# One stage of an eight-layer kernel: spread scores loaded in four parts, and GpSimd's split released earlier

### Which function is being tuned?

```python
sim = jnp.einsum('pbnhd,pkhd->pbnhk', q, pk_keys)
scores, idx = jax.lax.top_k(sim, PK_TOPK)                 # 16 of 64 on each side
...
score = scores[0][..., :, None] + scores[1][..., None, :]
final_scores, pk_idx = jax.lax.top_k(score, FINAL_TOPK)   # 16 of 256
final_scores = jax.nn.softmax(final_scores, axis=-1)
...
k = jnp.einsum('bnhk,bnhkd->bnhd', kv_scores, keys_table[ind])
v = jnp.einsum('bnhk,bnhkd->bnhd', kv_scores, values_table[ind])
...                                                       # causal attention with k, v, then Wo
```

### Which lines change?

Two things are changed. The reads into `mov_e` are cut by pairs of the eight groups: 16 transfers instead of 4, all of the first pair ahead of the second, with a semaphore for each pair; `find_e` waits for one pair at chunks 0, 8, 16 and 24 instead of for all of them at chunk 0. And GpSimd's `split` no longer waits for VectorE's ranks of the same item (`ranked`), only for the softmax's normaliser and for the turns of the item before.

```diff
@@ spread_scores
                 sp.wait_ge(block_kept, 4 * m + 3)
+                sp.sem_inc(waited_s, 1)
+                for pair in range(4):
+                    reach(sp, spread[pair], 64 * m)
+                    sp.sem_inc(waited_s, 1)
...
-                for half in range(2):
-                    sp.dma_start(mov_e[b % 2][0:96, :, half, :],
-                                 firsts[half].rearrange("a i t -> (a i) t").unsqueeze(1).to_broadcast([96, 8, TK])) \
-                        .then_inc(spread, 16)
-                    sp.dma_start(mov_e[b % 2][96:120, :, half, :], seconds.rearrange("g a x t -> (a x) g t")) \
-                        .then_inc(spread, 16)
+                for pair in range(4):
+                    two = slice(2 * pair, 2 * pair + 2)
+                    for half in range(2):
+                        sp.dma_start(mov_e[b % 2][0:96, two, half, :],
+                                     firsts[half].rearrange("a i t -> (a i) t").unsqueeze(1)
+                                     .to_broadcast([96, 2, TK])).then_inc(spread[pair], 16)
+                        sp.dma_start(mov_e[b % 2][96:120, two, half, :],
+                                     seconds[two].rearrange("g a x t -> (a x) g t")).then_inc(spread[pair], 16)
@@ split
                 pool.wait_ge(z_ready, m + 1)
                 reach(pool, block_made, 4 * m)
-                pool.wait_ge(ranked, m + 1)
@@ find_e
-                if c == 0:
-                    pe.wait_ge(spread, 64 * m + 64)
+                if c % 8 == 0:
+                    pe.wait_ge(spread[c // 8], 64 * m + 64)
```

More of the change, by code:

```diff
@@ L1413, in memory_attention @@
         wq_in, wo_in = s.sem("wq_in"), s.sem("wo_in")
-        scattered, spread = s.sem("scattered"), s.sem("spread")
+        scattered, spread = s.sem("scattered"), [s.sem(f"spread{p}") for p in range(4)]
         e_made, d_made, exped, masked, used = (s.sem(n) for n in ("e_made", "d_made", "exped", "masked", "used"))
-        waited_v, waited_t, waited_p = s.sem("waited_v"), s.sem("waited_t"), s.sem("waited_p")
+        waited_v, waited_t, waited_p, waited_s = (s.sem(f"waited_{n}") for n in "vtps")
         sims_made, sims_kept, chosen, z_ready = (s.sem(n) for n in ("sims_made", "sims_kept", "chosen", "z_ready"))
```

### What did one profiled run look like?

One profiled execution on the slowest core, in us unless ns is written; L12 is line 12 of the kernel. 1 busy time (PEld: TensorE's weight loads), 2 busy tenths in 40 slices (PEclk: granted clock), 3 DMA queues, 4 the chain that ended last, 5 costly groups with the idle time before them and its releaser, 6 DMA issues. The chain is left out here.

```text
span 7332.1 us, 106847 instructions
## 1 busy us (share of the span) xinstructions
PE 5265.4 (72%) x31993; PEld 3009.7 (41%) x31993; DVE 5016.7 (68%) x13435; ACT 2425.5 (33%) x5680; POOL 1103.9 (15%) x1112
## 2 busy tenths in 40 slices
PE   2433343344658888888888888888888878877868
PEld 1100013223524344444443444443444448876767
DVE  8798998555567777677676776776677744446653
ACT  3312110000234444444444444444444432223333
POOL 2232330685010000000000000000000000001000
PEclk6555555667679999999999999999999975558979
DMA  0000000000011211211212112112121100000000
GB/s 7 1 0 0 0 14 3 4 4 3 15 37 37 49 37 37 49 37 37 49 37 49 37 37 49 37 37 49 37 49 37 37 20 4 4 7 5 0 10 5
DMA packets 191579, 178.60 MB, mean 24 GB/s; under 512 B 34738, under 2 KB 185204, under 8 KB 190708
## 3 DMA queue, kind: packets, MB, share of 16 engines
q1 hardware_dynamic: 181876, 170.48, 10.6%
q0 software_dynamic: 9216, 2.08, 0.5%
HBM read 147.30 MB, written 25.22 MB: 24 GB/s over the span
## 5 line engine op out<-in xcount | busy, mean ns | idle before, releaser
L1571 PE MATMUL me_kv<-me_weight,me_table 128*128 128x484 f32 x4096 | 2163.8, 611 | 0.0
L1843 DVE SCALAR_TENSOR_TENSOR me_weight<-me_d_bank,me_raw 128x484 f32<-128x484 f32 x2048 | 1345.6, 657 | 1150.6 <-PE me_d_bank L1562 889.1
L1743 ACT ACTIVATE me_raw<-me_e_bank 128x484 f32<-128x484 f32 x2048 | 1173.8, 573 | 1848.8 <-PE me_e_bank L1554 1839.1
L1554 PE MATMUL me_e_bank<-me_mov_e,me_pick_e 120*128 120x484 bf16 x2048 | 794.9, 388 | 558.4 <-DMA me_mov_e<-me_seconds 558.1
L1571 PEld LDWEIGHTS me_kv<-me_weight,me_table 128*128 128x128 f32 x4096 | 743.5, 200 | 258.8 <-issue 70.0
L1562 PE MATMUL me_d_bank<-me_mov_d,me_pick_d 128*128 128x484 bf16 x2048 | 789.2, 385 | 0.4 <-DVE me_weight L1843 0.3
L1554 PEld LDWEIGHTS me_e_bank<-me_mov_e,me_pick_e 120*128 120x128 bf16 x2048 | 205.5, 100 | 1068.1 <-issue 780.0
L605 PE MATMUL ma_banks<-ma_bc_parts,ma_pick 96*128 96x484 bf16 x512 | 229.0, 603 | 489.9 <-DVE ma_state L764 414.6
L1525 POOL TENSOR_TENSOR me_shift<-me_lowest,me_log_total 121x4 f32<-121x4 f32 x64 | 12.9, 202 | 3505.1 <-DVE me_src_d L1864 3505.1
L1562 PEld LDWEIGHTS me_d_bank<-me_mov_d,me_pick_d 128*128 128x128 bf16 x2048 | 209.2, 102 | 653.5 <-issue 498.6
L1131 PE MATMUL gw_sums<-gw_spread,gw_row_hot 128*121 128x320 f32 x576 | 198.0, 511 | 278.6 <-DVE gw_spread L1180 278.6
(11 more groups left out here) (635 smaller groups left out, 8601.0 us busy)
## 6 DMA issues: line engine op xcount, KB each, us to landing
me_mov_e<-me_firsts SPq DMA_DIRECT2D x128, 726.0 KB
me_mov_e<-me_seconds SPq DMA_DIRECT2D x128, 181.5 KB
me_table<-in_memory SPq DMA_DIRECT2D x32, 512.0 KB, 3.9
me_firsts<-me_staged SPq DMA_DIRECT2D x192, 60.5 KB
me_seconds<-me_staged SPq DMA_DIRECT2D x192, 60.5 KB
gw_src_rows<-src_table,gw_src_at POOLq DMA_INDIRECT x144, 2.4
gw_dst_rows<-dst_table,gw_dst_at POOLq DMA_INDIRECT x144, 2.3
gt_dst_i<-in_L_ffn_edge_index SPq DMA_DIRECT2D x1, 1024.0 KB, 5.3
```

Of the source, the lines that this page charges most:

```text
L1554: nc.tensor.matmul(e_bank[:, c % 2, 0:TK], pick_e[:, c % 2, :], mov_e[b % 2][:, c // 4, c // 2 % 2, :], start=True, stop=True).then_inc(e_ ...
L1571: ins = nc.tensor.matmul(kv[:, b % 2, 0:TK], table[:, c, :], weight[:, c % 4, :], start=(c == 0), stop=(c == CHUNKS - 1))
L1743: nc.scalar.activation(raw[:, c % 4, :], e_bank[:, c % 2, 0:TK], ACT.Exp).then_inc(exped, 1)
L1843: nc.vector.scalar_tensor_tensor(out=weight[:, c % 4, :], in0=d_bank[:, c % 2, 0:TK], scalar=15.5, in1=raw[:, c % 4, :], op0=ALU.is_le, op ...
```

### What were the times without the change?

| what | value |
|---|---|
| time, median of 3 (lowest to highest) | 7332.94 us (7330.5 to 7336.52) |
| the profiled execution: its time, its span | 7333.96 us, 7332.1 us |
| busy share of the span: TensorE, VectorE, ScalarE, GpSimd | 72%, 68%, 33%, 15% |
| the four reads into `mov_e` of one item, KB each | 2 x 726.0 from `firsts`, 2 x 181.5 from `seconds` |
| median length of one exclusive or in the ranks (L1852) | 1.215 us |

### What was expected?

TensorE, running in a fixed order, was taken to bound the stage, its stop for the spread scores lying on the path. 7333 - 416 (wait) - 96 (clock) + 26 (split) = 6847 us; predicted 6845 us, between 6750 and 6970.

### Did it help?

New time over old: 0.9339, so faster.

With the change the kernel takes 6847.97 us (median of 4 runs, 6839.82 to 6856.42) against 7331.72 us for the kernel before beside it: a ratio of 0.9339, 95% interval 0.9323 to 0.9356. The profiled execution spans 6841.4 us instead of 7332.1.

A forecast was written before the change was run, and what follows sets the result against it.

The forecast's parts named there:

- The size of the wait: TensorE's stop for the spread scores in each of 64 items: 2.2 us instead of 8.7, a gain of 416 us.
- The clock: TensorE's products behind the wait: upper clock level stays, chance 3 in 4; 1.5 us an item, a gain of 96 us.
- The earlier split: GpSimd's split beside VectorE's exclusive or: gains nothing, may slow VectorE, which paces those chunks; 0.4 us an item, 26 us cost.
- a way to a slower kernel: Reads and split: first quarter lands with the last, split holds up VectorE 4.88 us an item; 7645 us, slower at 0.05.

### Why was the prediction right, and where it was not?

The main cause: in the kernel before, TensorE stood still 8.7 us in each of the 64 items (one head and one block of tokens each) until all 1.8 MB of spread scores had been read back; now it waits for the first quarter alone, 2.4 us. Its waits for the scores fell from 558.1 to 152.6 us. With the quarters alone, GpSimd's split waiting for VectorE's ranks as before, the kernel took 6850.34 us, against 6847.97 with both parts and 7332.85 for the kernel before, measured beside it. With the same quarters, but the first product waiting for all four, it took 7255.78 us. So 405 of the 482 us come from waiting for one quarter only, with the faster products behind the shorter wait, and not from the smaller transfers.

Step by step:

- The size of the wait: 2.2 us an item was forecast, from a quarter of the transfer time and the issue of four transfers. It was 2.4 in the mean; without the first item, whose wait of 12.26 us stands in front of the stage's first product, 2.2 (140.3 us over 63). The forecast gain of 416 us was 405.5. Right. That the bytes of the first part set it was shown by halves in place of quarters: 4.8 us an item and 7069.15 us.
- The clock: it was forecast that it would stay at the upper level behind a 2 us wait, with 3 chances in 4. Of the 2.4 us an item that the lower level had cost, 1.5 were set as the gain, 96 us, the rest being taken back by ScalarE's normaliser. This step failed as a mechanism, and its sum came out by luck. The clock did not stay: a score product behind the wait was slow (over 450 ns, where the median is 369) in 36 of 64 items, the first item with its wait of 12.26 us and 35 of the 63 others. In 28 none was, at nearly the same length of wait: after 2.13 us the clock read 0.53 over the next 3.6 us, and one item later, after 2.14 us, it read 1.00. Nor is a part taken back of that size to be seen: TensorE's idle time in the stage outside the waits for the scores was 10.6 us in all (150.9 less 140.3), where 0.9 us an item would be 58. By the clock's records TensorE ran at the lower level for 317.7 us behind the waits of the 63 items in the kernel before and for 122.8 now. Half of the difference, 97 us, is about the 93.7 us by which its busy time in the stage fell (3340.13 to 3246.41); had the clock stayed up in every item, about 159 us would have come back (an estimate, half of 317.7). With halves, where the wait is 4.8 us, every item still had a slow product, and only 18.8 us of busy time came back.
- The earlier split: it was forecast to lengthen the exclusive or and to cost 26 us, since VectorE would pace those chunks. The first half is right: the exclusive or went from 1215 to 1367 ns, 39.0 us in all, more than forecast. The second half is wrong. With the earlier split alone the exclusive or took 1303 ns, and the stage lasted 3879.9 us, as before. In those chunks TensorE is the slower one: four of them take it 7.93 us, while VectorE's four masks, with their exclusive or, took 6.82 us before and 7.55 us with the split beside them, and VectorE's masks kept TensorE waiting 0.3 us in the whole run. The kernel before already pointed there: in 18 us of chunks in which the split ran, TensorE was busy 18.00 us and VectorE 15.81. So the term of 26 us should have been nothing that can be resolved. Whether the earlier split gains or costs a few microseconds is open: the kernel with quarters alone and the one with both parts differ by 2.4 us, less than single runs of one kernel do.
- The forecast of 6845 us was thus near for a sum of 405.5 us of waits (416), 93.7 us of clock (96), and no cost of the split that can be resolved (26). Against that stands TensorE's other idle time in the stage, which rose from 0.6 to 10.6 us; 9.4 us of it lie in front of the fourth score product of five items, each the first of its head, and the profile names nothing that they waited for, so their cause is open. In the stage itself the account closes: 388.9 us less idle time of TensorE and 93.7 us less busy time are the 482.6 us by which it is shorter; the first item's wait, 6.7 us shorter, stands in front of it.

The prediction also named a way to a slower kernel: sixteen transfers sharing the DMA engines so that the first quarter lands with the last, and the split holding up VectorE for its whole 4.88 us an item. Neither happened: in the item shown the first product began at 4036.56 us, before the last transfer was issued at 4038.65, and with the earlier split alone the stage kept its length.

### What carries over to other kernels?

When an engine waits for one large load of which it first uses a part, cut the load in the order of use and give each part its own semaphore: the wait then is for the first part alone, here 8.7 us for the whole, 4.8 for the first half and 2.4 for the first quarter. No product here waited for a later quarter. Look at the clock behind the wait too; here the step from 4.8 to 2.4 us of waiting brought 77 us of faster products besides 156 us of waiting. And before charging an engine's longer instructions to the time, look at whether any engine waited for it, and compare in the timeline how fast the engine beside it goes through the same chunks.

### What did the runs show of the hardware?

VectorE's exclusive or and GpSimd's operations held each other up, by turns. Rows of one item's timeline with the full change:

```profile
4042.05 1.22 DVE L1857 TENSOR_TENSOR me_match<-me_code,me_step 121x2048 int16<-121x2048 int16 x1
...
4042.08 1.44 POOL L1537 CAST me_parts<-me_moved 121x256 bf16<-121x256 f32 x1
...
4043.60 0.67 POOL L1538 TENSOR_TENSOR me_parts<-me_rest,me_parts 121x256 bf16<-121x256 f32 x1
...
4043.75 1.60 DVE L1857 TENSOR_TENSOR me_match<-me_code,me_step 121x2048 int16<-121x2048 int16 x1
...
4044.23 1.65 POOL L1539 TENSOR_TENSOR me_rest<-me_moved,me_parts 121x256 f32<-121x256 f32 x1
```

The cast that began just behind the first exclusive or took 1.44 us (400 ns in the kernel before) and ended after it. The second exclusive or began while a GpSimd operation ran and took 1.60 us, 0.39 more than the usual 1.21; the GpSimd operation after it took 1.65 us instead of 0.67 and ended 0.5 us behind it. So whoever is first seems to keep the other waiting, rather than both going at half speed. Over the whole stage, 126 of the 256 exclusive ors took over 1.3 us with the full change, and each of the 126 began while a GpSimd operation ran; with the split waiting for the ranks, none began so and none took over 1.23 us. The Trainium skill, "Trainium Architecture — The Big Picture", section "What this means for kernel authors", says that VectorE and GpSimd contend for a shared port pair in SBUF and that it is an exclusive lock and not a division of bandwidth; the rows above agree, with 1.60 us against 1.21 and 1.65 against 0.67.

Two more were not expected. With the full change the granted clock fell behind the wait in 35 of the 63 items after the first, where the waits ran from 1.97 to 3.08 us, and stayed at 1.00 in 28, with waits from 1.85 to 2.42 us; so the length of the wait alone did not decide it there, and what did is open. And sixteen transfers of the same bytes ended sooner than four: with the first product waiting for all of them the wait was 8.0 us an item instead of 8.7, and from the first issue to the first product it took 9.90 us instead of 11.06, in the mean of the items after the first.
